# Turning a 0/1 matrix by transposing transfers instead of by TensorE, with a double-buffered source

### What does this kernel compute?

```python
def hypergraph_conv(x, adj, W, b):
    N, C, _ = adj.shape
    H = (adj != 0).astype(x.dtype)
    w = adj.reshape(N, -1)[:, :C]
    xw = jnp.einsum('ncd,hd->nch', x, W)
    Dn = jnp.einsum('nce,ne->nc', H, w)
    Dn = jnp.where(Dn > 0, 1.0 / Dn, 0.0)
    Be = H.sum(axis=1)
    Be = jnp.where(Be > 0, 1.0 / Be, 0.0)
    m = Be[:, :, None] * jnp.einsum('nce,nch->neh', H, xw)
    return Dn[:, :, None] * jnp.einsum('nce,neh->nch', H, m) + b

h = jax.nn.relu(hypergraph_conv(x, adj, W1, b1))      # 256 -> 512
h = layer_norm(h, gamma, beta)
y = hypergraph_conv(h, adj, W2, b2)                   # 512 -> 256
out = _layernorm(x + (y + x))                         # x: (128, 128, 256) f32
```

### What does the change do?

`inc_bf` gets a second buffer. From group 2 on its four blocks are turned by DMA transfers with `transpose=True`, SBUF to SBUF, issued by SyncE behind `spread_d_inv` and ahead of the load of x; those who read the turned matrix wait for the transfers. TensorE's `turn_incidence` and ScalarE's `copy_inc_t` are left for groups 0 and 1 only; for group 2 ScalarE widens a copy to f32. VectorE makes the low part of v (`low_v`) before the inverses, and in the first group compares for group 3 earlier. For the last group the squares are turned and reduced as for the others, in a free PSUM bank, and one `z_variances` comes later. The diff, cut to its core:

```diff
--- before.py
+++ after.py
@@ -87,7 +87,7 @@
-        inc_bf = sb("inc_bf", [P, G4, P], BF16)
+        inc_bf = sb("inc_bf", [P, 2, G4, P], BF16)
         group_w = sb("group_w", [P, 3 * G4], BF16)
@@ -120,7 +120,6 @@
         ps_adj = ctx.enter_context(nc.psum_tensor("ps_adj", [P, 512], F32))
-        last_q = ps_adj[:, 0:G4]
@@ -134,6 +133,7 @@
         d_all_in = [sem(f"d_all_in{p}") for p in range(2)]
+        inc_t_in = [sem(f"inc_t_in{p}") for p in range(2)]
@@ -252,6 +252,16 @@
+        def by_dma(k, off):
+            return not (isinstance(k, int) and grp(k, off) < 2)
+        def wait_inc_t(eng, k, off):
+            if by_dma(k, off):
+                wait(eng, inc_t_in[off % 2], 16 * G4 * (k + off // 2))
+            else:
+                wait(eng, inc_t_ready, grp(k, off) + 1)
         def whole(k, off, i):
@@ -264,10 +274,11 @@
-        def sums_of_squares(k, off):
+        def turned_squares(k, off):
             if isinstance(k, int) and grp(k, off) == GROUPS - 1:
-                return last_q
-            return q_sum
+                return ps_adj[:, :].rearrange("p (j i) -> p j i", i=P)
+            return ps_v[:, :, 512 - P:512]
@@ -302,6 +313,12 @@
                              ).then_inc(d_all_in[p], 16)
+            def turn_incidence(k, off):
+                p = off % 2
+                for j in range(G4):
+                    sp.dma_start(inc_t_bf[:, p, j], inc_bf[:, p, j], transpose=True).then_inc(inc_t_in[p], 16)
@@ -327,12 +344,19 @@
             def iteration(k, off, first, last):
                 g = grp(k, off)
-                if exists(k, off + 4):
+                if first:
+                    for ahead in (2, 3):
+                        load_adj(k, ahead + 2)
+                        turn_incidence(k, ahead)
+                elif exists(k, off + 4) and not (isinstance(k, int) and g == 1):
                     load_adj(k, off + 4)
...
                     spread_d_inv(k, off + 2)
+                    if exists(k, off + 3) and not first:
+                        turn_incidence(k, off + 3)
                     wait(sp, u_done, DB * (g + 1))
@@ -410,7 +434,7 @@
             def weigh_high(k, off):
                 g, p = grp(k, off), off % 2
-                wait(pool, inc_t_ready, g + 1)
+                wait_inc_t(pool, k, off)
                 wait(pool, s_done, g - 1)
@@ -549,11 +573,14 @@
                 last = nc.scalar.activation(inc_t_bf[:, p], turned_inc(k, off)[:, 0:256].bitcast(BF16), ACT.Copy)
-                if isinstance(k, int) and g == 0:
+                if g == 0:
                     last.then_inc(first_inc_ready, 1)
-                if not in_parts(k, off):
-                    last = nc.scalar.activation(whole(k, off, 0), turned_inc(k, off)[:, 0:256].bitcast(BF16), ACT.Copy)
+                last = nc.scalar.activation(whole(k, off, 0), turned_inc(k, off)[:, 0:256].bitcast(BF16), ACT.Copy)
                 last.then_inc(inc_t_ready, 1)
+            def widen_inc_t(k, off):
+                wait_inc_t(act, k, off)
+                nc.scalar.activation(whole(k, off, 0), inc_t_bf[:, off % 2], ACT.Copy).then_inc(inc_t_ready, 1)
@@ -575,7 +602,7 @@
             def weigh_edges(k, off):
                 g, p = grp(k, off), off % 2
-                wait(act, inc_t_ready, g + 1)
+                wait_inc_t(act, k, off)
                 wait(act, s_done, g - 1)
@@ -584,6 +611,7 @@
                 else:
+                    act.wait_ge(inc_t_ready, g + 1)
                     wait(act, inv_ready, g + 1)
@@ -637,13 +665,12 @@
                                          ).then_inc(w2_hi_ready, 1)
-                copy_inc_t(k, off + 2)
                 h_high(k, off, 1)
...
                     u_high(k, off + 1, db)
-                copy_inc_t(k, off + 3)
+                widen_inc_t(k, off + 2)
                 weigh_edges(k, off + 2)
@@ -681,8 +708,6 @@
                 u_high(k, off + 1, 0)
-                if exists(k, off + 3):
-                    copy_inc_t(k, off + 3)
                 u_high(k, off + 1, 1)
@@ -696,9 +721,12 @@
             def incidence(k, off):
...
                 wait(dve, adj_in[p], loads(k, off))
-                wait(dve, inc_turned, g)
-                wait(dve, sums_done, g)
-                nc.vector.tensor_scalar(inc_bf[:, :, :], adj_sb[:, p], 0.0, None, ALU.not_equal
+                if by_dma(k, off - 2):
+                    wait_inc_t(dve, k, off - 2)
+                else:
+                    wait(dve, inc_turned, g - 1)
+                wait(dve, sums_done, g - 1)
+                nc.vector.tensor_scalar(inc_bf[:, p], adj_sb[:, p], 0.0, None, ALU.not_equal
                                         ).then_inc(inc_ready, 1)
@@ -721,6 +749,9 @@
                 wait(dve, inv_ready, g + 1)
+                if exists(k, off + 1) and not (isinstance(k, int) and g < 3):
+                    wait(dve, inc_ready, g + 2)
+                    wait(dve, s_done, g)
                 nc.vector.scalar_tensor_tensor(d_inv[:, off % 2], sums8[:, G4:2 * G4], 0.0, inv[:, G4:2 * G4],
@@ -754,7 +785,7 @@
             def sum_squares(k, off):
...
                 wait(dve, sq_turned, g + 1)
-                nc.vector.tensor_reduce(q_sum, ps_v[:, :, 512 - P:512], AX.X, ALU.add).then_inc(q_summed, 1)
+                nc.vector.tensor_reduce(q_sum, turned_squares(k, off), AX.X, ALU.add).then_inc(q_summed, 1)
@@ -771,9 +802,8 @@
                 wait(dve, mean_sq_ready, done)
-                if exists(k, off + 1):
-                    wait(dve, q_summed, g + 1)
-                nc.vector.scalar_tensor_tensor(h_raw[:, cols], sums_of_squares(k, off)[:, cols], 1.0 / d_hid, mean_sq[:, cols],
+                wait(dve, q_summed, g + 1)
+                nc.vector.scalar_tensor_tensor(h_raw[:, cols], q_sum[:, cols], 1.0 / d_hid, mean_sq[:, cols],
                                                ALU.mult, ALU.add).then_inc(h_raw_ready, n)
@@ -883,16 +913,16 @@
                 scale_at(k, off + 1)
+                incidence(k, off + 3)
                 h_low(k, off, 0)
...
                                             ).then_inc(w2_lo_ready, 1)
-                h_low(k, off, 1)
-                incidence(k, off + 3)
                 read_sums(k, off + 2)
                 inverses(k, off + 2)
+                h_low(k, off, 1)
                 beta_sums()
@@ -932,14 +962,15 @@
                 z_shifts(k, off - 1, (0,))
+                sum_squares(k, off)
                 h_means(k, off, (0,))
...
                 z_moments(k, off - 1, 1)
-                z_variances(k, off - 1, 1)
                 h_means(k, off, (1,))
...
                 v_rows(k, off, 1)
+                z_variances(k, off - 1, 1)
                 z_rows(k, off, 0)
@@ -967,9 +998,9 @@
                 v_rows(k, off - 1, 1)
+                low_v(k, off - 1, 0)
                 if exists(k, off + 2):
                     inverses(k, off + 2)
-                low_v(k, off - 1, 0)
                 h_low(k, off, 0)
@@ -991,13 +1022,8 @@
             def turn_incidence(k, off):
...
                 wait(pe, inc_ready, g + 1)
-                if isinstance(k, int) and g in (2, 3):
-                    pe.wait_ge(at_ready, 2)
-                    wait(pe, inc_t_ready, g)
-                else:
-                    wait(pe, at_ready, g - 1)
                 for j in range(G4):
-                    last = nc.tensor.transpose(turned_inc(k, off)[:, j * 64:(j + 1) * 64].bitcast(BF16), inc_bf[:, j],
+                    last = nc.tensor.transpose(turned_inc(k, off)[:, j * 64:(j + 1) * 64].bitcast(BF16), inc_bf[:, off % 2, j],
                                                ident_bf[:, :])
@@ -1006,7 +1032,7 @@
                 else:
-                    wait(pe, inc_t_ready, g + 1)
+                    wait_inc_t(pe, k, off)
                 if isinstance(k, int) and g == 3:
@@ -1023,7 +1049,7 @@
                 for j in range(G4):
-                    nc.tensor.matmul(ps_y[:, 3 * j:3 * j + 3], inc_bf[:, j], count_w[:, :], start=True, stop=True)
+                    nc.tensor.matmul(ps_y[:, 3 * j:3 * j + 3], inc_bf[:, off % 2, j], count_w[:, :], start=True, stop=True)
                 for j in range(G4):
@@ -1035,8 +1061,6 @@
                     pe.wait_ge(u_lo_ready, 2)
-                elif exists(k, off + 1) and not (isinstance(k, int) and g == 0):
-                    wait(pe, inc_t_ready, g + 2)
                 for j in range(G4):
@@ -1086,18 +1110,11 @@
             def turn_squares(k, off):
...
                 wait(pe, sq_all_ready, g + 1)
-                turned = ps_v[:, :, 512 - P:512]
+                if not exists(k, off + 1):
+                    wait(pe, at_ready, g + 1)
+                turned = turned_squares(k, off)
                 for j in range(G4):
                     last = nc.tensor.transpose(turned[:, j], sq_all[:, j * P:(j + 1) * P], ident[:, :])
-                last.then_inc(sq_turned, 1)
-
-            def sum_last_squares():
-
-                pe.wait_ge(sq_all_ready, GROUPS)
```

(8 more changed lines are left out.)

### What does the profiler show before the change?

One profiled execution on the slowest core, in us unless ns is written; L12 is line 12 of the kernel. 1 busy time (PEld: TensorE's weight loads), 2 busy tenths in 40 slices (PEclk: granted clock), 3 DMA queues, 4 the chain that ended last, 5 costly groups with the idle time before them and its releaser, 6 DMA issues. The chain is left out here.

```text
span 542.8 us, 14054 instructions
## 1 busy us (share of the span) xinstructions
PE 529.0 (97%) x4130; PEld 494.0 (91%) x4130; DVE 442.7 (82%) x1050; ACT 442.2 (81%) x816; POOL 443.7 (82%) x487
## 2 busy tenths in 40 slices
PE   8899999999999999999999999999999999999993
PEld 7699999999999999999999999999999999999982
DVE  4667898878889788889878889888888978878886
ACT  4848998888988888889888899888888988887751
POOL 4568888889888888988888988888988888888553
PEclk9989999999999999999999999999999999999998
DMA  8124343234243234244234444324424413323112
GB/s 251 55 79 100 97 118 79 78 114 116 78 116 100 63 108 116 77 116 113 57 101 116 100 93 116 86 71 114 116 77 116 98 65 109 97 74 85 40 39 79
DMA packets 60777, 51.86 MB, mean 96 GB/s; under 512 B 6484, under 2 KB 56408, under 8 KB 60760
## 3 DMA queue, kind: packets, MB, share of 16 engines
q1 hardware_dynamic: 60760, 51.65, 34.8%
HBM read 34.80 MB, written 16.84 MB: 95 GB/s over the span
## 5 line engine op out<-in xcount | busy, mean ns | idle before, releaser
L1122 PE MATMUL ps_v<-w_hi,h_hi 128*128 128x258 f32 x512 | 135.5, 286 | 0.0
L1122 PE MATMUL ps_v<-w_lo,h_hi 128*128 128x256 f32 x512 | 133.1, 283 | 0.0
L532 ACT ACTIVATE h_sb<-hid,b_col 128x512 f32<-128x512 f32 x128 | 87.3, 683 | 48.8 <-PE hid L1082 48.7
L423 POOL TENSOR_TENSOR sq_pair<-h_sq 128x512 f32<-128x512 f32 x63 | 98.6, 1584 | 32.2 <-ACT h_sq L545 32.2
L1122 PE MATMUL ps_v<-w_hi,h_lo 128*128 128x258 f32 x512 | 105.6, 288 | 0.0
L1082 PE MATMUL hid<-u_hi,w_hi 128*128 128x512 f32 x256 | 102.9, 402 | 0.0
L1082 PE MATMUL hid<-u_hi,w_lo 128*128 128x512 f32 x256 | 99.8, 390 | 0.0
L1122 PEld LDWEIGHTS ps_v<-w_hi,h_hi 128*128 128x128 f32 x512 | 98.2, 192 | 0.1
L1122 PEld LDWEIGHTS ps_v<-w_lo,h_hi 128*128 128x128 f32 x512 | 97.0, 189 | 0.0
L599 ACT ACTIVATE out_sb<-z_sb,z_shift,z_rstd 128x256 f32<-128x256 f32 x120 | 62.5, 590 | 36.9 <-DVE z_shift L817 36.9
L751 DVE TENSOR_TENSOR h_lo<-h_sb,h_hi 128x1024 fp32r<-128x1024 f32 x64 | 86.2, 1346 | 4.2 <-ACT h_hi L540 4.1
(11 more groups left out here) (142 smaller groups left out, 1123.5 us busy)
## 6 DMA issues: line engine op xcount, KB each, us to landing
x_sb<-in_x SPq DMA_DIRECT2D x32, 512.0 KB, 6.1
out<-out_sb SPq DMA_DIRECT2D x30, 512.0 KB, 2.9
adj_sb<-in_adj SPq DMA_DIRECT2D x32, 256.0 KB, 6.1
d_inv_all<-d_inv_rows SPq DMA_DIRECT2D x30, 256.0 KB, 5.2
w_rows<-in_L_gnn_W SPq DMA_DIRECT2D x2, 512.0 KB, 5.5
out<-out_sb SPq DMA_DIRECT2D x3, 256.0 KB, 2.1
d_inv_rows<-d_inv SPq DMA_DIRECT2D x30, 2.0 KB, 1.4
gamma_all<-in_L_gnn_gamma SPq DMA_DIRECT2D x1, 256.0 KB, 6.8
```

The source lines that it names most:

```text
L423: nc.gpsimd.tensor_tensor(sq_pair[:, i], h_sq[:, 2 * i], h_sq[:, 2 * i + 1], ALU.add).then_inc(pair_ready, 1)
L532: nc.scalar.activation(h_sb[:, hb], ps_hid[hb % 2][:, :], ACT.Relu, bias=b1_col[:, hb:hb + 1]).then_inc(h_ready, 1)
L1122: last = nc.tensor.matmul(ps_v[:, b, 0:n], h[:, hb, nodes_b], w[:, hb, 0:n], start=(piece == 0 and i == 0), stop=(piece == 2 and i == 1))
```

### How long did it take before?

| | before |
|---|---|
| time, median of 3 runs | 544.83 us (542.86 to 546.72) |
| profiled execution: time, span | 544.63 us, 542.8 us |
| PE busy | 529.0 us, 97% |
| PEld busy | 494.0 us, 91% |
| DVE busy | 442.7 us, 82% |
| ACT busy | 442.2 us, 81% |
| POOL busy | 443.7 us, 82% |
| share of 16 DMA engines, SyncE's queue | 34.8% |

### What happened to the run time?

The kernel now needs 1.9% more time.

The changed kernel took 555.04 us (median; 553.47 to 556.42), the kernel before beside it 544.69 us: a ratio of 1.0188 (95% interval 1.0141 to 1.0235), slower by 10 us.

What follows compares the result with a forecast made beforehand. TensorE, busy in every microsecond of the middle 441 us, was taken to bound the kernel. 544.8 - 6.9 (transposes) - 0.3 (end) gave about 537.6 us; predicted 538 us, 8 times in 10 between 533 and 566.

Steps and rivals of the forecast that it cites:

- TensorE's transposes: Every group: taking four bf16 transposes off TensorE saves 0.23 us a group, 6.9 us over 30 groups, all on the path.
- TensorE never waits there: Middle 441 us: TensorE is busy in every microsecond, so all 6.9 us of removed transposes lie on the path.
- v's rest ahead of the inverses: Every group: v's rest, ending at 250.13 shortly before TensorE needs it, moves ahead of 0.5 us of inverses, gaining a margin.
- The queue: SyncE's transfers: four transposing ones delay the adj load by 2.6 us, to 261.1, just before VectorE's comparison at 261.25.
- the bad case: Transposing transfers hold the queue 1.1 us each; adj load 1.6 us late, TensorE stalls 1.1 us in 28 groups, about 568 us.
- The range: Whole kernel: 8 times in 10 between 533 and 566 us, around a predicted 538 us.
- The end: Last group: eight products, 1.05 us long, become four transposes, against one more VectorE reduction; about 0.3 us gained.
- The start: Beginning of the kernel: taken as unchanged.
- The length of a group: Middle of the kernel: 441 us hold 28 groups, 15.75 us each.

### Why was the prediction wrong?

The forecast was a gain of 7 us, from 544.8 to 538 us; the kernel got 10 us slower, 555.04 against 544.69 us. The main cause: the change lengthens a chain of VectorE and GpSimd that the busy shares do not show, and that was already as long as TensorE's work. The chain runs from the scaling of the mixing matrix over the inverses, the low parts of h, GpSimd's weighted edges and sums of squares, and its `z_rstd`, back to VectorE's next scaling. Two edits lengthen it. The first moves v's rest (the low part of v) ahead of the inverses: alone it made the kernel before 4.9 us slower (549.44 against 544.51 us), and undoing it alone made the changed kernel 6.9 us faster (548.11 against 555.04 us). The second puts two new waits on VectorE ahead of `d_inv`, which cost 4.3 us (550.75 us with them on SyncE). With both undone the kernel took 544.43 us, with all transposing transfers in place.

Point by point:

- **TensorE's transposes were to bring 6.9 us: "All of it lies on the path, since TensorE never waits there."** This step failed. The size was about right: a group's four take 0.20 us on TensorE by the spacing of their starts, against 0.23 predicted. That TensorE is busy all the time says that it is a limit, not that it is the only one. With both harmful edits undone the transposes were gone and it bought nothing: 544.43 us, and 16.07 us a group against 16.09, since TensorE waited 0.2 us a group for VectorE instead. Only when half of one GpSimd sum was left out as well (1.29 us became 0.74, so 0.55 us a group off the chain) did the saving appear: 536.88 us, against 544.32 us for the kernel before with the same half left out.
- **"TensorE never waits there" was read from its busy time**, 441 of 441 us in the middle. For the kernel before it was nearly true (16.09 us a group, and 16.06 with half the GpSimd sum left out), but busy time cannot show it: recorded matmuls overlap (the mixing products are 0.28 us long and start 0.12 us apart), so a wait of 0.2 us disappears in them. With both edits undone TensorE is still busy for 440.92 of these 441 us, and for 441.00 in the kernel before with v's rest put first, which is 4.9 us slower.
- **v's rest ahead of the inverses was to gain TensorE a margin.** This failed as well, and with the wrong sign. TensorE did not need the margin, and the inverses, which now come behind v's rest, start 0.6 to 0.7 us later in the group. GpSimd's weighted edges wait for them, start 0.4 to 0.5 us later and then run against the second low part of h, which takes 2.06 us. Before, it took 1.82 us in every second group and 1.21 in the others, where the low part of v ahead of it took 1.35 instead of 0.68. The second low part of h now ends 0.37 us later in each group, about half of it by the order and half by the two waits: with the waits on SyncE it is about 0.2 us. TensorE's records show a wait for it in 26 groups, 5.7 us in all.
- **The two new waits of VectorE were not in the sum.** What they wait for is long done, so they seemed free. They put 0.16 us between the reciprocal and `d_inv` in each group.
- **The queue was named as the danger**: four transposing transfers ahead of the adj load were to delay it, in the bad case until VectorE's comparison stalls. Transposing transfers are indeed slower to issue than plain ones, 1.23 us each against 0.66, more than the 1.1 us of the bad case. But nothing came late. The adj load issued at 252.31 us serves not the next comparison, which the prediction expected at 261.25 us and which started at 261.59, but the one a group later. In the changed kernel no engine waits for such a load.
- **The range** was 533 to 566 us, and 555 us lies in it by luck: its upper part was made for the stall of the queue, which did not come. The kernel got slower for another reason than the one given.
- **The end** gained 0.4 us (39.4 to 39.0 us from the last scaling to the end), near the 0.3 us of the prediction. The start is unchanged within 0.4 us.
- **The length of a group** was taken as 15.75 us, 28 groups in 441 us; the scalings are 16.09 us apart, so 27.4 groups.

### What carries over to other kernels?

An engine that is busy to 100% can share its place with a chain of other engines, each busy to 82%, and its busy time does not fall when that chain holds it up by 0.2 us in each group of 16 us. Before counting a saving on it as gained, look at how long the others wait for it in each period. Here VectorE waited for TensorE's turned squares only 10.1 us in 29 groups, 0.35 us each, and not even that was room: with the transposes gone and the two edits undone 5.0 us of it remained, in groups where VectorE came last, and the period had moved by 0.02 us. With half a GpSimd sum left out of the kernel before, the same waits were 30.5 us, and there the whole saving fitted (544.32 to 536.88 us). Where VectorE and GpSimd both read SBUF, the order on one sets the start on the other, so put first what the other engine waits for, and count a wait that is already met as an instruction on a chain like this one.

### What did the runs show of the hardware?

- A 128x128 bf16 transposing transfer from SBUF to SBUF holds SyncE for 1.23 us (1.09 to 1.32) and lands 2.4 us after its issue, with other transfers around it. A plain issue took 0.39 us, 0.66 from one to the next. The 120 of them brought 19,200 packets more (60,777 to 79,977) and 3.9 MB more.
- 120 such transfers beside the work of all engines cost nothing measurable: 544.43 us with them and the two edits undone, 544.51 us before, and within a middle group the second `h_lo` ends at the same place to 0.02 us. The Trainium skill says that transfers and engines reach SBUF by separate ports and cannot contend with each other (SBUF — State Buffer, SBUF: two separate sides); this trace agrees, with the same 1.21 us for an undisturbed `h_lo` in both kernels.
- Two waits on semaphores that are already met cost VectorE 0.16 us ahead of one small instruction (`d_inv` 0.40 us behind `inv` with them, 0.24 without).
- A VectorE instruction with two SBUF inputs and a GpSimd one that reads SBUF take their time one after the other: `h_lo` 1.21 us alone and 1.82 to 2.06 against `edge_inc`, `edge_inc` 1.04 alone and 1.5 against VectorE.
- TensorE's busy time stayed at 440.92 and 441.00 of 441 us in kernels where it lost about 0.2 us in each group to waiting.
